# Six heads' weights cut in pieces during attention, constants written once, one power per group, and a new order of the first stage

## What was changed

- `CUTS`: 10 heads' weights are cut in the first stage, two in each of five periods and none in the sixth. The other six are loaded and cut in 18 pieces of 342 or 340 columns, 1 or 2 in each of the first 12 head steps; the 32 small units follow in head steps 12 to 47. The values' matmuls of heads 10 and later wait for their pieces.
- The columns of ones of cross attention's values are written for the first batch alone. The marks in `cat` are written for the first batch and, from batch 7 on, for each one.
- The power behind the second layer norm's scale is taken for four batches at once, in the last batch of a group.
- The lists of steps of the first stage are reordered, and two `w:small` steps of ScalarE stand later in attention.

```diff
-CUTS = (3, 3, 3, 3, 3, 1)
+CUTS = (2, 2, 2, 2, 2, 0)
+WHOLE = sum(CUTS)
+THIRD = (0, 342, 684, HW)
+PIECES = 3 * (NH - WHOLE)
+UNITS = PIECES + SMALL
...
-        2:scores.0 2:scores.1 2:cat 2:maxima.0 2:maxima.1 2:exp.0 3:turn_c 2:scores.2 2:exp.1 2:maxima.2
-        3:project 2:scores.3 2:exp.2 2:context.0 1:turn 2:maxima.3 1:keys 2:context.1 2:exp.3 1:query
+        2:scores.0 2:scores.1 2:cat 2:maxima.0 2:maxima.1 2:exp.0 2:exp.1 3:turn_c 3:project 2:scores.2
+        2:scores.3 1:turn 2:maxima.2 2:maxima.3 2:context.0 2:exp.2 1:keys 2:context.1 2:exp.3 1:query
...
-        w:cut.0 2:cat 2:maxima.0 2:v_hi 2:exp.0 2:maxima.1 w:cut.1 2:p_hi.0 3:turn_c 2:exp.1 2:maxima.2
-        1:x_hi 2:p_hi.1 2:exp.2 2:p_hi.2 1:turn 2:maxima.3 2:c_hi.0 1:qk_hi 2:exp.3 2:c_hi.1 2:p_hi.3 3:z_hi
-        1:square 2:c_hi.2 w:cut.2 3:turn_z 1:cat 2:c_hi.3
+        w:cut.0 2:v_hi 2:cat 2:maxima.0 2:maxima.1 2:exp.0 2:p_hi.0 3:turn_c 2:exp.1 1:x_hi w:cut.1 2:p_hi.1
+        1:turn 2:maxima.2 2:maxima.3 2:exp.2 2:c_hi.0 2:p_hi.2 1:qk_hi 2:exp.3 2:c_hi.1 2:p_hi.3 3:z_hi
+        1:square w:cut.2 2:c_hi.2 3:turn_z 1:cat 2:c_hi.3
...
-        1:x_rs 1:y_cut 2:p_lo.0 2:v_ones 1:x_lo 2:p_lo.1 2:p_lo.2 3:z_rs 1:qk_lo 2:p_lo.3 3:x_rs 1:qk_pow
+        1:x_rs 1:y_cut 1:x_lo 2:v_ones 2:p_lo.0 2:p_lo.1 2:p_lo.2 3:z_rs 1:qk_lo 2:p_lo.3 3:x_rs 1:qk_pow
...
-        2:max.0 2:max.1 1:stats w:cut.0 1:mean 2:v_lo 2:max.2 1:qk_rs 1:x_norm w:cut.1 3:out 2:max.3 1:qk_w
-        2:c_sum.0 3:new_x 2:c_over.0 3:stats 2:c_add.0 1:qk_b 3:mean 2:c_lo.0 1:v_row 2:c_sum.1 1:k_row
-        2:c_over.1 2:c_add.1 3:z_norm 2:c_lo.1 1:q_row 2:c_sum.2 2:c_over.2 3:z_lo 2:c_add.2 2:c_lo.2 1:sum
-        2:c_sum.3 2:c_over.3 2:c_add.3 w:cut.2 2:c_lo.3
+        2:max.0 1:stats 2:max.1 w:cut.0 1:mean 2:v_lo 1:qk_rs 1:x_norm 1:qk_w 3:out 2:max.2 2:max.3 3:new_x
+        2:c_sum.0 3:stats 2:c_over.0 3:mean 2:c_add.0 1:qk_b 2:c_lo.0 1:v_row 2:c_sum.1 1:k_row 2:c_over.1
+        2:c_add.1 3:z_norm 2:c_lo.1 1:q_row 2:c_sum.2 2:c_over.2 2:c_add.2 3:z_lo 2:c_lo.2 1:sum 2:c_sum.3
+        2:c_over.3 2:c_add.3 w:cut.1 2:c_lo.3 w:cut.2
...
+        def units_at(slot):
+
+            first = PIECES * 2 // 3
+            if slot < first:
+                return range((3 * slot + 1) // 2, (3 * slot + 4) // 2)
+            n, slots = slot - first, 3 * NH - first
+            return range(PIECES + SMALL * n // slots, PIECES + SMALL * (n + 1) // slots) if n < slots else ()
+
+        def unit_columns(u):
+
+            if u >= PIECES:
+                c = NH * HW + (u - PIECES) * SW
+                return c, c, SW
+            h, a, b = WHOLE + u // 3, THIRD[u % 3], THIRD[u % 3 + 1]
+            return h * HW + a, base(h) + a, b - a
...
+                    if it < NH and it >= WHOLE and h % 2 == 0:
+                        pe.wait_ge(sem("stage_cut"), 1 + WHOLE + 3 * (it + 2 - WHOLE))
...
-                nc.gpsimd.tensor_copy(cat[:, :, 2, :], marks.rearrange("p (h d) -> p h d", d=XD))
+                if i == 0 or not ahead(i):
+                    nc.gpsimd.tensor_copy(cat[:, :, 2, :], marks.rearrange("p (h d) -> p h d", d=XD))
...
-                pool.wait_ge(*seen("xa_pv", i * NQ))
-                if i == 0:
-                    pool.wait_ge(sem("cst_in"), 16)
+                if i > 0:
+                    return
+                pool.wait_ge(sem("cst_in"), 16)
...
+                if j < GB - 1:
+                    return
+                n = i % 8 - j
                 pool.wait_ge(sem("xb_mv"), i + 1)
                 apart(pool)
-                rsqrt(rs8[:, i % 8:i % 8 + 1], b_ve, mv8[:, i % 8, 1:2], 1.0, 1e-5, 1, "xb", i + 1)
+                rsqrt(rs8[:, n:n + GB], b_ve, mv8[:, n:n + GB, 1], 1.0, 1e-5, GB, "xb", i // GB + 1)
```

More of the change, by code:

```diff
@@ L82 @@
     "act": """
-        w:small.0 w:late.0 2:cat w:small.1 a:hi_q.0 3:turn_c a:pT_hi.0 a:exp.0 2:maxima.0 a:hi_k.0 1:x_hi
-        a:hi_o.0 2:v_hi 2:exp.0 w:late.1 1:turn 2:p_hi.0 a:hi_v.0 w:small.2 a:pT_hi.1 a:exp.1 a:hi_q.1
-        1:square a:hi_k.1 a:hi_o.1 2:maxima.1 3:z_hi a:hi_v.1 w:late.2 2:exp.1 2:p_hi.1 2:c_hi.0 a:pT_hi.2
+        w:small.0 w:late.0 2:cat a:hi_q.0 3:turn_c a:pT_hi.0 a:exp.0 2:maxima.0 a:hi_k.0 1:x_hi a:hi_o.0
+        2:v_hi 2:exp.0 w:late.1 1:turn 2:p_hi.0 a:hi_v.0 w:small.1 a:pT_hi.1 a:exp.1 a:hi_q.1 1:square
+        a:hi_k.1 a:hi_o.1 2:maxima.1 3:z_hi a:hi_v.1 w:small.2 w:late.2 2:exp.1 2:p_hi.1 2:c_hi.0 a:pT_hi.2
         a:exp.2 a:hi_q.2 rB:exp a:hi_k.2 2:maxima.2 w:small.3 rA:square a:hi_o.2 2:exp.2 2:p_hi.2 w:late.3
@@ L129, in build @@
 def build(nc, x, yT, wa, wall, cst, ident, identb, maskb, pad, xg, y4, zb, x1d, x2t, out):
-    assert (WRES - NH * HW) % SMALL == 0 and sum(CUTS) == NH
+    assert (WRES - NH * HW) % SMALL == 0 and UNITS % 2 == 0 and WHOLE % 2 == 0
     with ExitStack() as ctx:
@@ L256, in build @@
         a_st, a_mv, a_ve, a_rs = sm[:, 72:78], sm[:, 78:80], sm[:, 80:81], sm[:, 81:82]
-        b_ve = sm[:, 90:91]
+        b_ve = sm[:, 84:88]
         b_ve2, b_rs2 = sm[:, 93:94], sm[:, 94:95]
@@ L419, in period @@
                     step(sum(CUTS[:p]) + number)
-                elif name == "w:small" and p >= FIRST and unit_at(s0 + number) is not None:
-                    step(unit_at(s0 + number))
+                elif name == "w:small" and p >= FIRST:
+                    for u in units_at(s0 + number):
+                        step(u)
                 elif name == "w:late" and p >= FIRST and late_at(s0 + number) is not None:
@@ L442, in staged @@
         def staged(kind):
-            return (NH // 2, NH // 2, NH // 2 + SMALL // 2)[kind]
-        def unit_at(slot):
-            return slot - slot // 3 if slot % 3 != 2 and slot < SMALL * 3 // 2 else None
+            return (WHOLE // 2, WHOLE // 2, WHOLE // 2 + UNITS // 2)[kind]
+        def units_at(slot):
[10 more added lines that the diff above has]
+            return h * HW + a, base(h) + a, b - a
         def yb_sem(m):
@@ L527, in load_small, with load_units @@
                 if u >= 2:
-                    sp.wait_ge(sem("stage_cut"), NH + u)
+                    sp.wait_ge(sem("stage_cut"), WHOLE + u)
                 else:
                     sp.wait_ge(sem(f"stage_in{u}"), 16 * staged(0))
-                c = NH * HW + u * SW
-                sp.dma_start(stg[:, u % 2, :], wall[:, c:c + SW]).then_inc(sem(f"stage_in{u % 2}"), 16)
+                c, _, n = unit_columns(u)
+                sp.dma_start(stg[:, u % 2, 0:n], wall[:, c:c + n]).then_inc(sem(f"stage_in{u % 2}"), 16)
+            def load_units(slot):
+                for u in units_at(slot):
+                    if u + 2 < UNITS:
+                        load_small(u + 2)
             def load_late(n):
@@ L537, in load_late @@
                 if n >= 4:
-                    sp.wait_ge(sem("stage_cut"), NH + SMALL + 1 + n - 3)
+                    sp.wait_ge(sem("stage_cut"), WHOLE + UNITS + 1 + n - 3)
                 sp.dma_start(late[n % 4], wall[:, WRES + (LATE - 1 - n) * ES:WRES + (LATE - n) * ES]).then_inc(
@@ L567, in _ @@
             for p in range(LAST):
+                if p >= FIRST:
+                    load_units((p - FIRST) * GB)
                 if FIRST <= p < NB - 1:
@@ L584, in _ @@
                     load_y(p + 1)
+                if p >= FIRST:
+                    load_units((p - FIRST) * GB + 1)
                 if 0 <= p - 2 < NB:
@@ L592, in _ @@
                         load_x1(g)
[L593 to L596, removed]
+                    for n in range(2, GB):
+                        load_units((p - FIRST) * GB + n)
                     if t == 1 and g >= 1:
@@ L615, in load_shared @@
                     sem(f"sh_in{g}"), 16)
-            sp.wait_ge(sem("stage_cut"), NH + SMALL + 1 + LATE)
+            sp.wait_ge(sem("stage_cut"), WHOLE + UNITS + 1 + LATE)
             load_shared(0)
@@ L769, in x2_context @@
                     pe.wait_ge(*seen("xa_vl", i + 1))
-                    pe.wait_ge(sem("xa_ones"), i + 1)
+                    pe.wait_ge(sem("xa_ones"), 1)
                     if not early(i):
@@ L1027, in _ @@
                 period("pe", steps, p)
-            pe.wait_ge(sem("stage_cut"), NH + 1)
+            pe.wait_ge(sem("stage_cut"), WHOLE + 1)
             pe.wait_ge(sem("mask_in"), 32)
@@ L1033, in _ @@
             g = NG - 1
-            pe.wait_ge(sem("stage_cut"), NH + SMALL + 1)
+            pe.wait_ge(sem("stage_cut"), WHOLE + UNITS + 1)
             s_gate_up(0, 0)
@@ L1122, in down_tile @@
                 last.then_inc(sem("d_ps"), 1)
-            pe.wait_ge(sem("stage_cut"), NH + SMALL + 1 + LATE)
+            pe.wait_ge(sem("stage_cut"), WHOLE + UNITS + 1 + LATE)
             pe.wait_ge(sem("table"), 3)
@@ L1257, in cut_small @@
                 act.wait_ge(sem(f"stage_in{u % 2}"), 16 * (staged(1) + u // 2 + 1))
-                c = NH * HW + u * SW
-                A(whi[:, c:c + SW], stg[:, u % 2, :], ACT.Copy, scale=WS).then_inc(sem("stage_hi"), 1)
+                _, c, n = unit_columns(u)
```

(11 more changed lines are left out.)

## The computation

```python
# cross attention (16 batches, 16 heads of 16; 112 main and 16 extra context rows)
q = _ln((x @ Wq + bq).reshape(b, s1, H, HD), qn_w, qn_b)
k = _ln(kv[..., :HD], kn_w, kn_b)
ctx = _attn(qT, k, v) + DCA_WEIGHT * _attn(qT, k_dca, v_dca)
x = x + jnp.tanh(g_xattn[0]) * (ctx @ Wo + bo)
...
# decoder layer on _layernorm(x): heads of 128, D = 256
x = rmsnorm(hidden_states, ln1_w)
scores = jnp.where(causal, jnp.einsum('bqnd,bknd->bnqk', q, k) * scale, -1e9)
attn = jnp.einsum('bnqk,bknd->bqnd', jax.nn.softmax(scores, axis=-1), v)
hid = hidden_states + jnp.einsum('bsd,hd->bsh', attn, o_w)
# then: top 4 of 16 experts for each row, and shared experts
```

## The kernel as it stood

| | |
|---|---|
| time, median of 3 runs | 993.75 us (993.18 to 994.84) |
| the profiled execution's own time | 991.21 us |
| its span in the profile | 989.3 us |
| TensorE (PE) busy | 865.2 us, 87% of the span |
| VectorE (DVE) busy | 784.0 us, 79% |
| ScalarE (ACT) busy | 662.3 us, 67% |
| GpSimd (POOL) busy | 513.7 us, 52% |

### Its profile

How to read it: one execution, slowest core, us unless ns; L and a number is a source line. 1 busy time by engine, 2 the same in 40 slices (tenths; PEclk the granted TensorE clock), 3 DMA queues, 4 the chain that set the end, 5 groups by cost and what they waited for, 6 DMA issues and landing times. The chain is left out here.

```text
span 989.3 us, 23819 instructions
## 1 busy us (share of the span) xinstructions
PE 865.2 (87%) x8200; PEld 616.3 (62%) x8200; DVE 784.0 (79%) x1925; ACT 662.3 (67%) x1611; POOL 513.7 (52%) x608
## 2 busy tenths in 40 slices
PE   3466689999999998999999899998999589999970
PEld 1233356777777676676767677676765357777750
DVE  5788978878788888989998776778867777777738
ACT  3678868888887777778788676666653136666640
POOL 5688873556456364777745264210542615555550
PEclk8576569999999999999999999999999889999996
DMA  5322410101000010122000123014131534444439
GB/s 180 97 78 73 144 62 23 30 23 49 20 13 27 23 51 8 56 83 71 25 15 10 64 91 123 35 27 140 55 129 43 192 107 150 153 155 143 142 131 358
DMA packets 47827, 84.08 MB, mean 85 GB/s; under 512 B 6448, under 2 KB 36528, under 8 KB 47664
## 3 DMA queue, kind: packets, MB, share of 16 engines
q1 hardware_dynamic: 39792, 61.60, 19.7%
q0 software_dynamic: 6912, 19.93, 5.7%
q10 hardware_dynamic: 1008, 1.03, 0.3%
HBM read 52.92 MB, written 31.98 MB: 86 GB/s over the span
## 5 line engine op out<-in xcount | busy, mean ns | idle before, releaser
L665 PE MATMUL ps<-whi,ar 128*128 128x256 f16 (+1 forms) x800 | 226.6, 283 | 18.8 <-DVE ar L1765 9.5
L667 PE MATMUL ps<-whi,ar 128*128 128x256 f16 (+1 forms) x800 | 226.3, 283 | 0.0
L666 PE MATMUL ps<-wlo,ar 128*128 128x256 f16 (+1 forms) x800 | 226.2, 283 | 0.0
L1544 POOL TENSOR_TENSOR ar<-ar,sm 128x512 f32<-128x512 f32 x64 | 69.8, 1091 | 157.8 <-DVE sm L1831 157.8
L1459 POOL TENSOR_TENSOR sm<-sm,mhalf 128x1 f32<-128x1 f32 (+2 forms) x72 | 125.4, 1741 | 6.0
L665 PE MATMUL ps<-ar 128*128 128x128 f16 (+1 forms) x768 | 117.7, 207 | 8.9 <-DVE ar L1715 4.4
L1595 POOL DMA_INDIRECT y<-ar,idx x80 | 76.9, 962 | 90.8 <-ACT ar L1429 76.4
L666 PE MATMUL ps<-ar 128*128 128x128 f16 (+1 forms) x768 | 117.5, 206 | 0.0
L667 PE MATMUL ps<-ar 128*128 128x128 f16 (+1 forms) x768 | 117.5, 206 | 0.0
L665 PE MATMUL ps<-ar,whi 128*128 128x512 f16 x292 | 112.3, 385 | 0.1
L667 PE MATMUL ps<-ar,wlo 128*128 128x512 f16 x292 | 112.0, 383 | 0.0
(11 more groups left out here) (236 smaller groups left out, 2277.6 us busy)
## 6 DMA issues: line engine op xcount, KB each, us to landing
ar<-xg SPq DMA_DIRECT2D x80, 144.0 KB
ar<-in_wall SPq DMA_DIRECT2D x16, 512.0 KB, 3.7
stg<-in_wall SPq DMA_DIRECT2D x32, 188.0 KB, 2.5
ar<-in_wall SPq DMA_DIRECT2D x8, 608.0 KB, 4.5
whi<-y SPq DMA_DIRECT2D x4, 1024.0 KB, 8.8
wlo<-y SPq DMA_DIRECT2D x4, 1024.0 KB, 17.5
xg<-in_pad SPq DMA_DIRECT2D x1, 2304.0 KB
xg<-x1d SPq DMA_DIRECT2D x4, 512.0 KB, 4.2
```

The lines of the kernel that those rows point to most:

```text
L665: mm(o, l_hi, r_hi, start=start, stop=False, skip_group_check=True)
L666: mm(o, l_hi, r_lo, start=False, stop=False, skip_group_check=True)
L667: return mm(o, l_lo, r_hi, start=False, stop=stop, skip_group_check=True)
L1544: TT(pr, pr, eq4.unsqueeze(2).broadcast_to([P, GB, S]), ALU.mult).then_inc(sem("p_n"), 1)
```

## On the chip

Change in run time: -0.38%.

The changed kernel takes 990.91 us (median of 20 runs, 987.0 to 995.45) beside 994.28 us for the kernel before (20 runs, 992.07 to 997.4): ratio 0.9962, 95% interval [0.9948, 0.9976]. By the ratio it is 3.8 us faster (2.4 to 5.2). The profiled execution took 989.61 us with a span of 987.8 us, 1.5 us less than the span before.

The account below looks back on a forecast made before the run. The prediction took VectorE as the bound until attention starts and TensorE within attention. From 993.75 us it took 10 for the first stage and added 1.5 for waits in attention: about 985 us, range 978 to 991.

Parts of the forecast that it names:

- Three terms of the sum: First stage: 8.3 us from six cuts, 2 us from GpSimd's work and new order; attention: 1.5 us charged for waits.
- The charge for the pieces in attention, 1.5 us: First twelve head steps: 18 pieces, 0.46 us each on VectorE, mostly hidden; 1.5 us charged for waits in ordered queues.
- VectorE's slack of 8 us in 50: Attention: VectorE busy 41.85 of 50 us, so some 0.4 us more per head step was to fit in.
- the case against the forecast: Attention: every piece delays its head step, twelve steps lose 1.1 us each, 13 us; total 997 us; chance of slower 0.06.
- The six cuts taken out of the first stage, put at 8.3 us: First stage, VectorE: taking out six of 16 cuts was to save about 8.3 us by the mean.
- The mean of 1.385 us a cut: First stage, VectorE: mean time of a cut, near the 1.5 us between rounds with three and two cuts.
- 22.2 and 20.7 us from one round with three cuts and one with two: First stage, VectorE: round lengths between bias additions at 91.27, 113.50 and 134.21 us; their difference is 1.5 us.
- The 2 us for GpSimd's work and the new order: First stage: GpSimd loses about 1.2 us a round, exponentials and next norm come earlier; 2 us estimated for all this.
- the 10 forecast: First stage: it was to end about 10 us earlier, from the cuts, GpSimd's work and the new order.

## Afterwards

### Why the prediction was right on the direction and wrong on the size

It forecast 985 us, 9 us faster than 993.75; measured is 990.91 beside 994.28, 3.4 us faster. The direction was right. Three terms of the sum failed, and the main cause of the small gain is the first: moved into attention, the weights' pieces cost 7.8 us there, where 1.5 was charged.

**The charge for the pieces in attention, 1.5 us, is the step that cost the forecast.** I took TensorE's 49.65 of 50 us as the bound there and VectorE's slack of 8 us in 50 as room for the pieces. The slack of an engine over 50 us says nothing about a wait inside its fixed list. Measured at the maxima of a head's scores, which VectorE takes once in each head step, the change is 6.57 us ahead of the kernel before at the first and 1.26 us behind at the twelfth: 7.8 us lost (7.5 in a second trace of the same kernel, from 9.42 to 1.95 us ahead). It goes in three jumps, in the third head step of each of the first three periods. The larger part is the load of a piece: it goes into one of two staging buffers, can be issued only when VectorE has finished the piece two before (154.50 us in the first case), and lands 2.9 us later (2.4 in the median), while ScalarE is there after 0.9 us and idles 2.01 us. With a third buffer, and work and lists unchanged, ScalarE's waits for these loads are gone, and the three jumps shrink from 2.62, 2.55 and 3.13 us to 1.0 us each; the kernel then took 988.43 and 987.47 us in two sets of runs, where the change took 990.91 and 992.11. The remaining 3 us go with the pieces' own work: two pieces, 0.85 us on ScalarE, stand ahead of what VectorE then waits 0.70 us for in the first of these steps. With no pieces at all, every head's weights cut whole in the first stage, the first of these steps takes 11.02 us, as before the change, where it takes 13.64 in the changed kernel and 12.01 with the third buffer. I had named both in the case against the forecast (every piece delays its head step, in the engines' queues and behind a load into two buffers), with 13 us; they came to 8, in three of the twelve steps.

**The six cuts taken out of the first stage, put at 8.3 us, were worth 2.7 to 3.75 us.** A round of that stage is one batch, told by the same bias addition on VectorE. With the pieces as the only change, five rounds went from 105.40 to 101.65 us and ended 2.72 us earlier, and the kernel went from 994.65 to 998.07 us: alone, the move of the weights loses. Two things were wrong. The mean of 1.385 us a cut held two of 2.17 us that ran beside a GpSimd subtraction; in the changed kernel a cut takes 1.21 us. And taking 22.2 and 20.7 us from one round with three cuts and one with two was too thin: the other rounds with three cuts before the change take 21.28, 20.11 and 21.07 us. VectorE was the busiest engine, but with 5 us of 75 taken from it GpSimd became the busiest, 65.29 of 75 us, and VectorE stood idle more, 13.7 us where it was 8.4.

**The 2 us for GpSimd's work and the new order came to 4.25 us by the length of the rounds, 5.26 by their end.** The dropped constants, marks and powers took another 1.47 us from the five rounds, the new order 2.78 us. That VectorE doesn't wait for most of GpSimd's work didn't hold once GpSimd was the busier of the two. The forecast also counted only two writes of 581 ns a round; a copy of the marks (609 ns) and a clearing (250 ns) fall away with them. By these two parts the sum of the first stage, 8.0 us in the rounds, came near the 10 forecast, for other reasons than the ones given: a price too high and one too low nearly made up for each other, which is luck. Of the 8.0 us 6.57 reached the first maxima in this trace, because the stretch between the last of these rounds and the first maxima took 14.32 us beside 12.91 before (12.28 in the second trace of the change).

By these terms the kernels are about level at the twelfth head step: one trace of the change is 1.26 us behind the kernel before, the other 1.95 us ahead. The gain at the end, 3.4 us, shows in the profiles later, where the forecast has no term, so the direction came out right in good part by luck too: 0.73 us up to the maxima of the 21st and 22nd head steps, 3.6 us up to those of the 41st and 57th, where TensorE's clock was granted in full after the change and fell to 0.66 to 0.67 before it. At the 57th one and the same kernel, with the third buffer, met both cases in two executions, so that part isn't shown to come from the change. At the 41st the three traces with pieces, two buffers and GpSimd's work dropped all kept the full clock and the five others did not, so there it may; what keeps it up is not known.

### What to carry to other kernels

When work is moved into a stage with slack, look at the chain of each moved piece, not at busy shares: which buffer it is loaded into, when that is freed, and how long a load takes beside the time until the engine gets there. Two pieces in one step need their loads issued one piece earlier, which here took a third buffer. And a stage whose busiest engine is at 89% can have the next one right behind it (here GpSimd, at 84%): price what is taken from it by the change of the round, over several rounds, not by the sum of the durations.

### What the runs showed of the hardware

In the head steps that also hold the routing of a group's rows (those that end with the 25th, 41st and 57th maxima) TensorE is less busy for some microseconds (2.81 of 5 us from 375 to 380 us in the first profile with a third staging buffer), and there the granted clock sometimes falls from its level of 2.4 GHz to that of 1.2 GHz and sometimes doesn't, in executions of one and the same kernel: a mean of 0.66 over 5 us in one profile of that kernel and 1.00 in the other, in the same head step, which took 15.04 and 13.56 us. The Trainium skill, TensorE: Matmul & The Clock Gate, section "Part 1: The HAM clock gate", calls the number of slow matmuls at the start of a kernel run-variable. These two profiles agree, for a place in the middle of one. It is the same where attention starts. Busy time and clock from 130 to 135 us, the changed kernel's first profile:

```profile
130.00:135.00 5.00, 3.83 (x25) 1.94 (x26) 2.38 (x8) 2.24 (x5) 4.52 (x4) 0.69 0.02 3
```

Its second profile:

```profile
130.00:135.00 5.00, 4.41 (x34) 2.42 (x31) 2.59 (x7) 2.76 (x5) 4.83 (x3) 1.00 0.01 3
```

From the last bias addition of the first stage to the first maxima it took 14.32 us in the first (126.23 to 140.55) and 12.28 in the second (125.42 to 137.70). A trace is then read best in stretches between such places; a difference of 1.5 to 2 us at one of them, in one trace of each kernel, says little about a change.
